# Two graph layers on eight cores: b2 laid into the sum banks by ScalarE, loads on two queues, other orders

### What does this kernel compute?

```python
# layer 0, per graph: e = A = adj (128x128), r = x (128x128), 64 Gauss centres
g  = exp(coeff * (e[:, :, None] - offsets) ** 2)
h  = softplus(g @ W1.T + b1) - log(2)
Wf = (h @ W2.T + b2) * A[:, :, None]
rf = r @ Wa.T
y  = einsum('jf,ijf->if', rf, Wf * A[:, :, None])
y  = (softplus(y @ Wd1.T + bd1) - log(2)) @ Wd2.T + bd2
x  = layernorm(x + y)
# layer 1
adj = adj + eye;  d = adj.sum(axis=2) ** -0.5        # inf -> 0
x  = layernorm(x + d[:, None] * adj @ (d[:, None] * (x @ weight)) + bias)
```

### What does the change do?

- b2 and bg come as 128 equal rows from the host in place of one row that the load repeats. ScalarE copies b2 into the bank of each second product (`lay_b2`, 12 times), and TensorE adds its product to it; `bias` and `bias_parts` are gone.
- The diagonal, the first weights and W2 with Wa are loaded from ScalarE's queue; the first half of adj is now first on SyncE's queue.
- WARM is 6 in place of 15, alternating between two banks, and all but one `idles` are gone.
- The last store waits for the verdict, which was read after the stores before.
- The banks' stays and the orders of TensorE, ScalarE, VectorE and GpSimd are others.

```diff
-WARM = 15
+WARM = 6
 STAYS = [
-    ["E0", "W11", "look100", "look101", "W31", "Y2", "bad"],
...
-    ["W20", "W30", "X40", "R00", "Y3"],
+    ["W00", "W11", "W21", "W31", "W40", "W50"],
+    ["W01", "W10", "W20", "W30", "W41", "W51"],
+    ["E0", "proj1", "turnd1", "E2", "lrf01", "E3", "turnl1", "X41", "t1_0", "R10", "t3_3"],
...
+    ["deg1", "wgc", "X11", "look001", "wp", "X21", "lrf10", "E4", "X50", "t1_1", "Y2", "bad"],
 ]
@@ SyncE
-            eng.dma_start(DROW[:, :], diagonal).then_inc(s_diag, 16)
-            eng.dma_start(CF[:, :], first).then_inc(s_first, 16)
             eng.dma_start(A[0][:, :, :], adjT[:, 0:W]).then_inc(s_A[0], 16)
-            eng.dma_start(CW[:, 0:2 * P], weights[:, 0:2 * P]).then_inc(s_w2, 16)
-            eng.dma_start(B2R[:, :], b2.broadcast_to([P, P])).then_inc(s_b2, 16)
+            eng.dma_start(B2R[:, :], b2).then_inc(s_b2, 16)
...
             for t in range(TAILS):
+                if t == TAILS - 1:
+                    eng.wait_ge(s_verdict, 1)
+                    flagged = eng.value_load(verdict[0:1, 0:1])
                 eng.wait_ge(dve_tail[t], at(TAIL_DVE, 0, "norm2"))
@@ TensorE
-            def bias(u, i):
...
             def lin2(u, i):
+                eng.wait_ge(act_laid[i], u + 1)
                 eng.wait_ge(act_h[i], u + 1)
...
-            for _n in range(WARM):
-                eng.matmul(banks[0][:, :], idle[:, 0:P], idle[:, :], start=True, stop=True)
+            for n in range(WARM):
+                last = eng.matmul(banks[n % 2][:, :], idle[:, 0:P], idle[:, :], start=True, stop=True)
+            last.then_inc(s_warm, 1)
             spread(0)
-            idles("deg0", 2)
+            idles("deg0", 1)
             degrees(0)
-            idles("X00", 2)
             lin1(0)
-            bias(0, 0)
-            bias(0, 1)
-            bias(1, 0)
-            bias(2, 0)
-            bias(1, 1)
             project(0)
+            degrees(1)
             project(1)
+            turn("direct", 0)
+            starts(0)
             lin2(0, 0)
+            spread(1)
             lin2(0, 1)
...
@@ ScalarE
+            def lay_b2(u, i):
+                if u == 0:
+                    eng.wait_ge(s_b2, 16)
+                    eng.wait_ge(s_warm, 1)
+                wait(eng, *vacant(f"W{u}{i}"))
+                eng.activation(bank(f"W{u}{i}")[:, :].rearrange("p (a b) -> p a b", b=P),
+                               B2R[:, :].unsqueeze(1).broadcast_to([P, SLOTS, P]), ACT.Copy).then_inc(act_laid[i], 1)
...
+            eng.dma_start(DROW[:, :], diagonal).then_inc(s_diag, 16)
+            eng.dma_start(CF[:, :], first).then_inc(s_first, 16)
+            eng.dma_start(CW[:, 0:2 * P], weights[:, 0:2 * P]).then_inc(s_w2, 16)
...
@@ VectorE
-            def bias_parts():
-                eng.wait_ge(s_b2, 16)
-                eng.tensor_copy(BIAS[:, :], B2R[0:65, :]).then_inc(s_b2parts, 1)
...
             mask(0)
-            bias_parts()
             rank(0, "top")
             rank(0, "left")
```

More of the change, by code:

```diff
@@ L66 @@
 STAYS = [
[9 rows of a table removed]
[8 rows of a table added]
 ]
 HOME = {stay: (b, n) for b, stays in enumerate(STAYS) for n, stay in enumerate(stays)}
-FIRST_SUM = [(1, 0), (2, 1), (0, 1), (0, 1)]
-LAST_SUM = [(3, 1), (4, 0), (5, 0), (5, 1)]
+FIRST_SUM = [(1, 0), (0, 1), (5, 0), (0, 1)]
+LAST_SUM = [(3, 1), (4, 0), (0, 1), (5, 1)]
 SPLIT = ["hi", "rest", "mid", "lo"]
@@ L131, in gnn_kernel @@
         WD2T, WDG, ident, WGC = (PAIR[:, i, :] for i in range(4))
-        B2R, BGR, BIAS = sb("b2_rows", [P, P]), sb("bg_rows", [P, P]), sb("b2_parts", [65, P], bf16)
-        b2rest, b2mid, b2rest2 = sb("b2_rest", [65, P]), sb("b2_mid", [65, P], bf16), sb("b2_rest2", [65, P])
+        B2R, BGR = sb("b2_rows", [P, P]), sb("bg_rows", [P, P])
         cols = sb("cols", [P, 9])
@@ L138, in gnn_kernel @@
         lane = sb("lane", [P, LISTS, REST])
-        onesb, onesw, minus_half = sb("onesb", [65, P], bf16), sb("onesw", [P, P]), sb("minus_half", [P, OWN])
+        onesw, minus_half = sb("onesw", [P, P]), sb("minus_half", [P, OWN])
         epsilon, halfc, w1abs = sb("epsilon", [P, 1]), sb("halfc", [P, 1]), sb("w1abs", [P, NG])
@@ L192, in gnn_kernel @@
         s_A, s_XT = both(sem, "adj_loaded"), both(sem, "xT_loaded")
-        s_out = sem("out_stored")
+        s_out, s_warm = sem("out_stored"), sem("warmed")
         s_pool, s_sel, s_ident, s_not, s_chosen, s_choose = (sem(n) for n in (
@@ L205, in gnn_kernel @@
         dve_listed, dve_splitL, dve_squareL, dve_pick = (both(sem, f"dve_{n}") for n in ("listed", "split_listed", "square_listed", "pick"))
-        act_dist = both(sem, "act_distance")
+        act_dist, act_laid = both(sem, "act_distance"), both(sem, "b2_laid")
         act_g, act_h, dve_hot = sem("gauss_done"), both(sem, "soft_done"), both(sem, "hot_done")
@@ L307, in _ @@
             eng.dma_start(CW[:, 2 * P:5 * P], weights[:, 2 * P:5 * P]).then_inc(s_w3, 16)
-            eng.dma_start(BGR[:, :], bg.broadcast_to([P, P])).then_inc(s_bg, 16)
+            eng.dma_start(BGR[:, :], bg).then_inc(s_bg, 16)
             for t in range(TAILS):
+                if t == TAILS - 1:
+                    eng.wait_ge(s_verdict, 1)
+                    flagged = eng.value_load(verdict[0:1, 0:1])
                 eng.wait_ge(dve_tail[t], at(TAIL_DVE, 0, "norm2"))
@@ L312, in _ @@
             eng.wait_ge(s_out, 16 * TAILS)
-            eng.wait_ge(s_verdict, 1)
-            flagged = eng.value_load(verdict[0:1, 0:1])
             with eng.If(flagged != 0):
@@ L525, in _ @@
-            bias(0, 1)
-            bias(1, 0)
-            bias(2, 0)
-            bias(1, 1)
             project(0)
+            degrees(1)
             project(1)
+            turn("direct", 0)
+            starts(0)
             lin2(0, 0)
+            spread(1)
             lin2(0, 1)
-            starts(0)
-            bias(4, 0)
+            bd_product()
             centred()
[L536 to L540, removed]
@@ L541, in _ @@
-            idles("bdp", 1)
-            bd_product()
-            idles("turnd1", 1)
+            starts(1)
+            look_up(0, 0, 0)
             turn("direct", 1)
-            idles("E2", 2)
+            look_up(0, 1, 0)
+            lin1(1)
             spread(2)
             list_features(0, 0)
-            lin1(1)
+            look_up(0, 1, 1)
             look_up(0, 0, 1)
[L550 to L553, removed]
+            list_features(0, 1)
@@ L554, in _ @@
+            look_up(1, 0, 0)
+            look_up(1, 1, 0)
+            folded()
+            list_features(1, 1)
+            lin2(1, 1)
+            look_up(1, 1, 1)
+            look_up(1, 0, 1)
             lin2(1, 0)
             lin1(2)
-            bias(4, 1)
-            bias(2, 1)
+            turn("list", 0)
             messages(1, 0, 0)
-            lin2(1, 1)
-            list_features(0, 1)
-            look_up(1, 1, 0)
             messages(1, 1, 0)
-            look_up(1, 0, 0)
@@ L564, in _ @@
[L564 to L568, removed]
+            messages(0, 1, 1)
             lin2(2, 1)
             spread(3)
-            bias(3, 1)
-            bias(3, 0)
-            bias(5, 1)
+            list_features(1, 0)
+            lin2(2, 0)
+            lin1(3)
+            messages(2, 1, 1)
             messages(2, 0, 0)
-            lin1(3)
+            turn("list", 1)
             messages(0, 0, 0)
-            messages(2, 1, 1)
@@ L578, in _ @@
-            turn("list", 1)
-            messages(0, 1, 1)
+            spread(4)
+            spread(5)
             lin2(3, 0)
-            spread(4)
             lin2(3, 1)
+            lin1(4)
             messages(3, 0, 0)
-            lin1(4)
-            messages(0, 1, 2)
             messages(3, 1, 0)
+            lin1(5)
+            tail_lin1(0)
             residual(0, 0)
+            messages(0, 1, 3)
             residual(0, 1)
-            tail_lin1(0)
-            lin2(4, 0)
             lin2(4, 1)
@@ L592, in _ @@
             tail_lin2(0, 0)
+            lin2(4, 0)
+            messages(4, 1, 1)
             tail_lin2(0, 1)
[L594 to L597, removed]
             messages(4, 0, 1)
+            lin2(5, 1)
+            tail_lin1(1)
+            residual(1, 0)
+            lin2(5, 0)
+            tail_lin2(1, 0)
+            tail_out(0)
+            messages(4, 0, 3)
+            messages(5, 1, 3)
+            messages(5, 0, 2)
@@ L599, in _ @@
+            tail_lin1(3)
+            residual(3, 0)
+            tail_out(1)
             messages(4, 0, 2)
+            messages(0, 1, 2)
+            tail_lin2(3, 0)
+            tail_lin1(2)
             residual(2, 0)
[L601 to L611, removed]
@@ L612, in _ @@
-            tail_out(1)
-            tail_lin1(2)
-            messages(5, 1, 3)
             tail_lin2(2, 0)
-            tail_lin1(3)
-            tail_lin2(3, 0)
-            idles("bad", 2)
+            tail_out(3)
             count_bad()
             tail_out(2)
-            idles("t3_3", 3)
```

(225 more changed lines are left out.)

20 lines of the change are left out of this document (1 added, 19 removed), and 11 rows, old and new, of the table STAYS.

### Where does the old version spend its time?

How to read it: one execution, slowest core, us unless ns; L and a number is a source line. 1 busy time by engine, 2 the same in 40 slices (tenths; PEclk the granted TensorE clock), 3 DMA queues, 4 the chain that set the end, 5 groups by cost and what they waited for, 6 DMA issues and landing times.

```text
span 82.4 us, 1519 instructions; the slowest of 8 cores (80.2 to 82.4 us)
## 1 busy us (share of the span) xinstructions
PE 70.2 (85%) x461; PEld 52.9 (64%) x461; DVE 51.2 (62%) x236; ACT 45.9 (56%) x101; POOL 20.8 (25%) x53
## 2 busy tenths in 40 slices
PE   3999935999889999999999999999889999957100
PEld 1336603996465959999759868799675998724000
DVE  4423059998799867983999330005796679757810
ACT  6041868047878998965538538660664961472400
POOL 7772929000999000000000000053004000271000
PEclk9999999999999999999999999999999999999996
DMA  0869892000000000000000000000000000110040
GB/s 2 89 108 62 151 325 78 0 4 8 0 0 0 0 0 4 0 0 8 0 0 0 0 0 0 8 0 0 0 4 0 0 0 0 69 63 8 0 139 4
DMA packets 2043, 2.34 MB, mean 28 GB/s; under 512 B 232, under 2 KB 1392, under 8 KB 2032
## 3 DMA queue, kind: packets, MB, share of 16 engines
q1 hardware_dynamic: 2032, 2.21, 13.7%
HBM read 1.68 MB, written 0.52 MB: 27 GB/s over the span
## 4 chain that ended last, share of the span: by engine, by line
PE 61%; DVE 12%; DMA 10%; issue 5%; ACT 3%; POOL 2%; SPq 2%; POOLq 0%
PE bank L467 12%; PE bank L450 11%; DMA b_rows<-b 10%; PE bank L435 6%; PE bank L374 5%; PE bank L384 5%; PE bank L488 4%; PE bank L497 3%; DVE ranks L925 3%; DVE left L918 3%; PE bank L507 3%; PE bank L330 2%; PE bank L479 2%; PE bank L441 2%; PE bank L363 1%
## 5 line engine op out<-in xcount | busy, mean ns | idle before, releaser
L1357 POOL TENSOR_TENSOR steepest<-steepest,UE 128x128 f32<-128x128 f32 x8 | 3.7, 465 | 42.4 <-ACT UE L744 42.0
L450 PE MATMUL bank<-later_weights,H 128*128 128x128 f32 x96 | 12.4, 277 | 0.0
L1012 DVE TENSOR_TENSOR Z<-bank,RF 128x512 f32<-128x512 f32 (+1 forms) x10 | 5.8, 581 | 10.1 <-PE bank L450 8.5
L450 PEld LDWEIGHTS bank<-later_weights,H 128*128 128x128 f32 x96 | 11.6, 192 | 0.7 <-issue 0.5
L467 PE MATMUL bank<-hot,Z 128*128 128x128 f32 x80 | 10.8, 276 | 0.5 <-DVE Z L1012 0.5
L467 PEld LDWEIGHTS bank<-hot,Z 128*128 128x128 f32 x80 | 10.2, 192 | 1.1 <-issue 0.7
L687 ACT ACTIVATE EX<-bank,first_weights 128x512 f32<-128x512 f32 x12 | 7.8, 684 | 5.3 <-PE bank L435 5.3
L695 ACT ACTIVATE H<-EX,halfc 128x512 f32<-128x512 f32 x12 | 8.3, 717 | 0.3 <-PE bank L450 0.2
L995 DVE TENSOR_SCALAR hot<-rows,ranks,squareD 128x128 f32<-128x128 f32 x24 | 7.3, 392 | 0.0
L675 ACT ACTIVATE DIFF<-bank,first_weights 128x512 f32<-128x512 f32 x6 | 4.1, 687 | 5.5 <-PE bank L412 2.8
L435 PE MATMUL bank<-G,first_weights 64*128 64x512 f32 x24 | 6.8, 640 | 0.0
(11 more groups left out here) (158 smaller groups left out, 135.0 us busy)
## 6 DMA issues: line engine op xcount, KB each, us to landing
A<-adjT SPq DMA_DIRECT2D x2, 256.0 KB, 7.4
XT<-x_features SPq DMA_DIRECT2D x2, 256.0 KB, 9.0
out_nodes<-OUT SPq DMA_DIRECT2D x1, 256.0 KB, 2.0
later_weights<-weights SPq DMA_DIRECT2D x1, 192.0 KB, 7.2
later_weights<-weights SPq DMA_DIRECT2D x1, 128.0 KB, 6.9
out_nodes<-OUT SPq DMA_DIRECT2D x1, 128.0 KB, 1.8
out_nodes<-OUT SPq DMA_DIRECT2D x2, 64.0 KB, 2.4
first_weights<-first SPq DMA_DIRECT2D x1, 102.0 KB, 2.0
```

Of the source, the lines that this page charges most:

```text
L450: last = eng.matmul(bank(stay)[:, bass.ts(p, P)], H[i][:, bass.ts(p, P)], W2T, start=False, stop=p == SLOTS - 1, skip_group_check=True)
L1012: last = eng.tensor_tensor(into, from_, rf, ALU.mult)
```

### How fast was the old version?

| | |
|---|---|
| three runs | 84.08, 88.86, 88.37 us (median 88.37) |
| the profiled execution | 84.25 us, its slowest core's span 82.4 us |
| spans of the cores | 80.2 to 82.4 us |
| granted clock of TensorE, mean of each core | 0.974 to 0.991 |
| busy: TensorE, VectorE, ScalarE, GpSimd | 70.2, 51.2, 45.9, 20.8 us |

### Did it help?

New time over old: 0.914, so faster.

| | before | after |
|---|---|---|
| time, median (lowest to highest, 4 runs) | 86.22 us (83.98 to 88.86) | 77.19 us (76.78 to 78.04) |
| ratio after to before, 95% interval | | 0.914 [0.9101, 0.9179] |
| the profiled execution | 84.25 us | 76.82 us |
| span of its slowest core, spans of all | 82.4 us, 80.2 to 82.4 | 75.0 us, 73.4 to 75.0 |
| busy: TensorE, VectorE, ScalarE, GpSimd | 70.2, 51.2, 45.9, 20.8 us | 64.2, 50.0, 49.9, 20.2 us |

The change made the kernel 8.6% faster.

The account below looks back on a forecast made before the run. Bounds: VectorE's ranking until about 20 us, gapless TensorE to 68 us, then a dependent tail. Gains of 3.0 (ranking), 1.3 (bias products) and 1.4 (fillers), less 2.0 given back: 84.25 - 5.7 + 2.0 = 80.5 us, range 77.5 to 84.5.

Parts of the forecast that it names:

- Until 20 us the bound is VectorE's ranking; starting it 5 us earlier brings 3.0 us: Kernel's start: without the split of b2, VectorE ranks 5 us earlier, of which 3.0 us counts as gain on the path.
- b2 products on the path, 1.3 us: TensorE: of twelve bias products at 0.38 us, four run in idle time; dropping the others gains about 1.3 us.
- ScalarE's copies and the new order give back 2.0 us: ScalarE: twelve added copies at 588 ns, 7.1 us in all, and the new order lose 2.0 us of the gain.
- Fillers, 1.4 us: TensorE: 14 fillers at 0.38 us stand in the chain for some 2 us; removing them gains 1.4 us.
- The strongest other side: TensorE's first 15 us: mostly idle, clock halves, early products take twice as long, ending near 86.5 us; slower given 0.15.
- The tail, forecast unchanged: Dependent small steps after 68 us: hardly change, as the verdict is there at 75.6 us, before the last normalisation at 78.4.

### Why was the prediction right in direction and short in size?

It named faster by 3.7 us, 80.5 us with a range of 77.5 to 84.5; the kernel takes 76.8 us (median of all runs 77.19), 7.2 us less than before, which is just below the range. The direction held; the size was half of what came.

**The main cause.** TensorE gets its needed work going earlier. The first product that makes ranks into edges, the first turn, comes at 13.94 us in place of 20.08 on the slowest core: 6.1 of the 7.4 us of span. From there to 60 us TensorE works almost without a gap in both kernels, so the end is set by how much of its work is done early and how much is left. By 30 us the kernel after has done 165 of the 420 products that the result needs, the kernel before 124; between 30 and 60 us both do the same number (214 and 215). The 41 products are worth 5.5 us at that stretch's pace. By the trace they come, in the first 30 us, from 24 warm-ups and fillers that became 7 (8.64 us busy against 3.35), six b2 products gone (1.63 us), and waits and gaps down from 4.3 to 2.6 us, less some 2.4 us because the first products ran at half the pace; that makes 6.2 us. Behind 30 us, six more b2 products are gone (1.8 us busy). The sum is read from traces. Of the single pieces that were put back, the form in which b2 and bg are read weighs most: with one row read 128 times in place of 128 rows, 132 products are done by 30 us in place of 165, and the kernel takes 3.0 to 4.2 us more. How the rest divides between fewer idle products and the new orders was not isolated.

**"Until 20 us the bound is VectorE's ranking; starting it 5 us earlier brings 3.0 us": the step that failed.** The ranking did start as early as foreseen (8.45 us in place of 13.37). But with just that done in the kernel before (b2 and bg as rows, b2 split ahead of the first mask) ranking began at 7.5 to 9.6 us and 1.4 us was gained, ratio 0.9833. TensorE's own start lay right behind as a second bound: 15 warm-ups, fillers, five b2 products and the second products of the first unit stood in its order ahead of the product that VectorE needs next, for which VectorE waited 2.27 us. The prediction had taken TensorE as waiting for VectorE there; once that wait goes, TensorE's own instructions add up to nearly the same time. In the kernel after, where those are fewer too, the first turn came 6.1 us earlier. So the start was mis-sized both ways: earlier ranking alone brought 1.4 us, the whole new start about twice the 3.0. This also is why warm-ups, which the sum left out, belonged in it.

**How b2 is read: put at nothing, worth 3.0 to 4.2 us.** The prediction had the load of b2 down as a wait of 8.59 us, and didn't ask whether it slows the others. With one row read 128 times in place of 128 rows, the kernel after takes 79.8 to 81.0 us: first weights land after 8.53 us in place of 4.55 and the first turn comes at 18.95 us in place of 13.94. In the kernel before with b2 loaded and split early, the one row gave 85.2 to 86.07 us and the rows 82.61 to 82.96 (ratios to the kernel before 1.0152 and 0.9833). With nothing else changed in the kernel before, the rows gave nothing that the runs show (83.74 and 84.18 us): b2 landed 2.2 us sooner, but its split took 4.0 us in place of 2.0. The effects don't add: in the kernel before, b2 as rows and off VectorE's path gave 1.4 us, the rows alone nothing, and dropping the fillers a loss of 3%, against 7.2 us together. Shortening TensorE's start there as well (6 warm-ups, one filler ahead of the first product, the first turn earlier, besides b2 off VectorE's path) gave a ratio of 1.01. Two queues for the loads brought 0.4 to 0.8 us.

**"b2 products on the path, 1.3 us" and "ScalarE's copies and the new order give back 2.0 us": measured only together.** With the twelve products put back in the kernel after and the copies taken away, it took 77.98 to 79.0 us, 1.2 to 2.2 us more; the span rose by 1.3 us. So the change of engine gains, where these two terms made it a loss of 0.7 us with the new order. The products were busy for 4.60 us, of which 3.3 did not show in the span; whether the copies had cost that much or TensorE had slack for it stays open. The copies took 7.3 us on ScalarE (615 ns each; 588 had been read from a like copy), and TensorE was idle for just 0.29 us between 30 and 60 us, against 0.52 before. Of the bias products, five and not four stood at 13.3 us before.

**"Fillers, 1.4 us": not borne out by themselves.** Without its fillers the kernel before became slower, ratio 1.0327. In the one execution profiled, four cores kept the clock and gained 0.7 to 2.6 us. On the other four the clock fell and the span was 2.2 to 4.1 us longer; one of them had waited 2.96 us for b2's parts, and its granted clock then had a mean of 0.72 over 5 us, but another fell without a wait for them. In the kernel after all but one of the fillers and that wait are gone together: TensorE has a granted clock of 1.00 from 10 to 65 us, and its longest wait between is 1.1 us. That the one was possible because of the other is inferred from these two kernels, not shown. The Trainium skill, "TensorE: Matmul & The Clock Gate", Part 1 on the clock gate, has the throttled state as the default, which activity releases; the core that waited agrees, with 3.43 us in place of 1.95 for the same sixteen products, and so do the starts of both kernels, where TensorE's first products run at half pace.

**The strongest other side (the clock is low at the start, 86.5 us): seen, and in the kernel after it cost little.** With 6 warm-ups the slowest core worked at half pace up to 9.5 us, with 15 up to 5.9. The eight products of the first E unit took 2.07 us, the eight of the first degrees 1.91 and the next four products 1.77, against 1.15, 1.05 and 1.13 before. That is some 2.4 us of TensorE's time, not the 6 assumed, and ahead of the first turn TensorE still waited 1.13 us for VectorE, so by this trace little of it was on the path. In the kernel before without fillers, the clock did fall later, at 86.3 to 87.6 us.

**The tail, forecast unchanged,** was: the last normalisation ends 3.7 us before the end of the span before (78.75 of 82.4) and 3.9 after (71.07 of 75.0).

### What carries over to other kernels?

Where one engine is gapless in the middle, count how much of its needed work is done by the time the gapless stretch begins. The moment of some first result tells the same only as long as the order behind it stays: with work moved behind the first turn it came 2.7 us earlier, and the span was no shorter. An engine that waits at the start can have its own queue as the next bound just behind the wait: add up its instructions from the start, fillers too, before pricing what another engine's earlier data brings. A load is not only its own wait: put back a piece of the change that looks like mere plumbing and measure it, as the form of one small load was the largest single piece here. And fillers may hold a clock across a wait that they cover; taken out alone they cost 3% here.

### What did the runs show of the hardware?

- A row of 512 bytes read 128 times from the device's memory by every core cost much more than 128 rows, and unevenly. Summed over the 512-byte packets of one core, the DMA engines' time in the traces was 18 to 20 us on all eight cores after; with the repeated row in the same kernel it was 28 to 79 us, with 66 us and more on the even cores and 40 or less on the odd ones; in the kernel before 18 to 75 us, with 63 and more on cores 0, 3, 4 and 6, so the even numbers are no rule. What stands behind the unevenness wasn't tried.
- A load in front is not only itself: with the repeated row of b2 issued first, first weights took 8.85 us to land on a queue of their own, so another queue did not shield them.
- TensorE's pace at the start was half: eight products in 2.07 us after six warm-ups, in 1.15 us after fifteen. The time of the first record of the full clock, at which the products' pace doubles, was 4.3 to 7.0 us over the cores of the kernel before and 9.4 to 12.4 us over those of the kernel after; with one row read 128 times it came as late as 18.4 us. The profile prints a granted clock of 1.00 for the time ahead of the first record, so early pace is to be read from the durations of like products.
- b2 is added by products that go on top of what ScalarE has written. The Trainium skill, "PSUM — Partial Sum Buffer", "The four PSUM rules", says that such writes don't touch the hidden bits that make a product add, and that an earlier product onto the same elements sets them. No run here tests this; it fits that the two banks of the second product are shared with nothing else, and that the copies wait for warm-ups that went to both.
